# One block for prologue and mixer: parameters on turned rows, mirrored tables, magnitudes by doubling on GpSimd

## The diff under test

The two blocks become one. The parameters are first transposed on PE and then computed on 128 partitions x 64; the later part of that arithmetic (51 dependent steps) goes from VectorE to GpSimd, together with all products with the mode weights. The tables are made about the middle of a chunk: only 64 phases per mode row are computed, and cosine and sine of the other half come by mirroring and a sign. Magnitudes are made group by group on GpSimd by seven doubling products from eight powers that ScalarE computes; the product of trigonometry and magnitude stays on VectorE at full size. The step from chunk to chunk is computed once instead of being copied out of each group's tables. W and its bias are centred by a PE product with (identity - 1/256). All eight rows of x have room at once; rows 3 and 5 are normalised on GpSimd (and the last chunk of every row), 0, 1, 2, 4, 6 on ScalarE, 7 on VectorE. Core of the diff:

```diff
+HT = P // 2
...
+    ACT_ROWS, POOL_ROWS, DVE_ROWS = (0, 1, 2, 4, 6), (3, 5), (7,)
...
+            def complex_product(out_re, out_im, a, b):
+
+                do(tt(prod[:], pairs[:, a].unsqueeze(2).broadcast_to([P, 2, 2, Q]),
+                      pairs[:, b].unsqueeze(1).broadcast_to([P, 2, 2, Q]), ALU.mult))
+                do(tt(out_re, prod[:, 0, 0], prod[:, 1, 1], ALU.subtract))
+                do(tt(out_im, prod[:, 0, 1], prod[:, 1, 0], ALU.add))
+
+            def reciprocal_root(r):
+
+                pair = slice(2 * r, 2 * r + 2)
+                pool.wait_ge(var_ready, r + 1)
+                ts(nmr[:, pair], small[:, 0, pair], -0.5, None, ALU.mult).then_inc(rstd_ready, 1)
+                tt(rstd[:, pair], small[:, 3, pair], minus_half[:], ALU.pow).then_inc(rstd_ready, 1)
+                pool.wait_ge(rstd_ready, 2 * r + 2)
+                tt(nmr[:, pair], nmr[:, pair], rstd[:, pair], ALU.mult).then_inc(nmr_ready, 1)
+
+            def normalise(tiles):
+                for b, c in tiles:
+                    pool.wait_ge(nmr_ready, b // 2 + 1)
+                    last = ts(xn[:, :, c * B + b], xraw[:, b, c], rstd[:, b, c:c + 1], nmr[:, b, c:c + 1],
+                              ALU.mult, ALU.add)
+                last.then_inc(norm_pool, 1)
+
+            def magnitudes(g):
+
+                if g >= 2:
+                    pool.wait_ge(tab_done, 2 * g - 2)
+                for k in range(7):
+                    n = 2 ** k
+                    if k > 0:
+                        pool.wait_ge(mag_step, MAG_STEPS * g + k)
+                    tt(mag[:, g % 2, :, P - 2 * n:P - n], mag[:, g % 2, :, P - n:P],
+                       powers[:, k, group(g)].unsqueeze(2).broadcast_to([P, GQ, n]), ALU.mult).then_inc(mag_step, 1)
...
+            pool.wait_ge(angle_ready, 1)
+            do(ts(w[:, 16], freq[:], P / 2 - 0.5, None, ALU.mult))
...
+            pool.wait_ge(decay_ready, 2)
+            pool.wait_ge(centre_ready, 2)
+            do(ts(t1, e1, 1.0, None, ALU.add))
+            do(tt(t0, t1, th, ALU.mult))
...
+            do(ts(pairs[:, X_, 1], sn, 1.0, None, ALU.mult))
+            reciprocal_root(0)
...
+            complex_product(pairs[:, P_, 0], pairs[:, P_, 1], N_, A_)
+            for k in range(2):
+                do(tt(pairs[:, P_, k], pairs[:, P_, k], inv, ALU.mult))
+            complex_product(pairs[:, Y_, 0], pairs[:, Y_, 1], C_, P_)
+            complex_product(cw[:, 0], cw[:, 1], Y_, E_)
...
+            magnitudes(0)
+            reciprocal_root(1)
+            complex_product(pairs[:, N_, 0], pairs[:, N_, 1], Y_, E_)
+            complex_product(dd[:, 0, :, 0], dd[:, 0, :, 1], N_, W_)
...
+            complex_product(pairs[:, P_, 0], pairs[:, P_, 1], E_, E_)
+            complex_product(pairs[:, Y_, 0], pairs[:, Y_, 1], P_, X_)
+            do(tt(step[:, 0, :, 0], pairs[:, Y_, 0], powers[:, 7], ALU.mult))
...
+            assert steps[0] == LATE, steps[0]
+            kernel_weights(0)
+            normalise(tiles_of((3,), SOON))
+            reciprocal_root(2)
+            normalise(tiles_of((5,), SOON))
+            reciprocal_root(3)
+            for b in range(B):
+                normalise([(b, C - 1)])
+            kernel_weights(1)
+            magnitudes(1)
+            for g in range(2, G):
+                kernel_weights(g)
+                magnitudes(g)
...
             def trigonometry(g):
+
                 act.wait_ge(frac_step, 3 * g + 3)
+                if g >= 1:
+                    act.wait_ge(tab_done, 2 * g)
                 act.activation(re[:], im[:], ACT.Abs).then_inc(trig_step, 1)
-                act.wait_ge(trig_step, 3 * g + 1)
-                act.activation(re[:], re[:], ACT.Sin, scale=-TWO_PI, bias=sh["half_pi"][:]).then_inc(trig_step, 1)
-                act.activation(im[:], im[:], ACT.Sin, scale=TWO_PI).then_inc(trig_step, 1)
+                act.activation(trig[:, 1, :, HT:P], im[:], ACT.Sin, scale=-TWO_PI).then_inc(trig_step, 1)
+                act.activation(trig[:, 1, :, 0:HT], im[:, :, ::-1], ACT.Sin, scale=TWO_PI).then_inc(trig_step, 1)
+                act.wait_ge(trig_step, TRIG_STEPS * g + 1)
+                act.activation(trig[:, 0, :, HT:P], re[:], ACT.Sin, scale=-TWO_PI,
+                               bias=half_pi[:]).then_inc(trig_step, 1)
+                act.activation(trig[:, 0, :, 0:HT], re[:, :, ::-1], ACT.Sin, scale=-TWO_PI,
+                               bias=half_pi[:]).then_inc(trig_step, 1)
...
+            for k in range(8):
+                last = act.activation(powers[:, k], alpha[:], ACT.Exp, scale=float(2 ** k))
...
+            trigonometry(0)
+            normalise(0)
+            normalise(1)
...
+            normalise(2)
+            normalise(4)
+            act.wait_ge(w_turned, 1)
+            act.activation(sh["wp"][:, 0], ps_w, ACT.Copy, scale=W_SCALE).then_inc(w_hi, 1)
+            act.activation(sh["bias"][:], ps_bias, ACT.Copy)
+            act.activation(sh["b1"][:], ps_b1, ACT.Copy).then_inc(out_of_w, 1)
+            normalise(6)
...
+            for h in range(KD):
+                for k in range(KD):
+                    pe.matmul(ps_w[:, h], wp_raw[:, k, h * P:(h + 1) * P], centre[:, k], start=(k == 0), stop=(k == KD - 1))
...
-                tt(turns[:], tcol.unsqueeze(1).broadcast_to([P, GQ, T]),
-                   modes[:, 1, group(g)].unsqueeze(2).broadcast_to([P, GQ, T]), ALU.mult).then_inc(frac_step, 1)
+                    dve.wait_ge(trig_step, TRIG_STEPS * g)
+                tt(turns[:], tcol.unsqueeze(1).broadcast_to([P, GQ, HT]),
...
             def tables(g):
+
                 if g >= 2:
                     dve.wait_ge(y_ready, J * (g - 1))
-                for k, part in enumerate((re, im)):
-                    dve.wait_ge(trig_step, 3 * g + 2 + k)
-                    tt(tab[:, g % 2, k], part[:], mag[:, group(g)], ALU.mult).then_inc(tab_done, 1)
-
-            def carries(g):
-
-                if g >= 2:
-                    dve.wait_ge(rec_step, REC_STEPS * (g - 1))
-                dve.wait_ge(tab_done, 2 * g + 2)
-                ends = [tab[:, g % 2, k, :, P:T] for k in range(2)]
-                to = step[:, g % 2]
+                dve.wait_ge(mag_step, MAG_STEPS * g + MAG_STEPS)
                 for k in range(2):
-                    ts(to[:, k, :, k:k + 1], ends[0], 1.0, None, ALU.mult).then_inc(step_done, 1)
-                    ts(to[:, k, :, 1 - k:2 - k], ends[1], (1.0, -1.0)[k], None, ALU.mult).then_inc(step_done, 1)
+                    dve.wait_ge(trig_step, TRIG_STEPS * g + (5, 3)[k])
+                    tt(tab[:, g % 2, k], trig[:, k], mag[:, g % 2], ALU.mult).then_inc(tab_done, 1)
...
+            phases(0)
+            statistics(0)
+            dve.wait_ge(late, 6)
+            dve.reciprocal(w[:, 5], w[:, 9]).then_inc(inverse_done, 1)
+            statistics(1)
+            variance(0)
+            for r in range(1, B // 2):
+                statistics(2 * r)
+                statistics(2 * r + 1)
+                variance(r)
+            tables(0)
+            for b in DVE_ROWS:
+                normalise(b)
+            phases(1)
+            dve.wait_ge(w_hi, 1)
+            stt(out=sh["wp"][:, 1], in0=ps_w, scalar=W_SCALE, in1=sh["wp"][:, 0], op0=ALU.mult,
+                op1=ALU.subtract).then_inc(out_of_w, 1)
+            lower_k(0)
+            scaled(0)
+            lower_x(0)
+            tables(1)
+            for g in range(G):
                 if there(g + 2):
                     phases(g + 2)
-                if there(g):
-                    recurrence(g, range(1, C - 1))
+                recurrence(g)
                 if there(g + 1):
                     lower_k(g + 1)
                     scaled(g + 1)
                     lower_x(g + 1)
                 if there(g + 2):
                     tables(g + 2)
-                    carries(g + 2)
```

More of the change, by code:

```diff
@@ L20 @@
 Q = D // J
-T = P + 1
+HT = P // 2
 GQ = 8
@@ L327, in mixer_groups, with mixer @@
-def mixer_groups(nc, io, sh):
+C_ID, C_POW, C_MASK = 0, P, P + HT
+C_CEN = C_MASK + J
+C_END = C_CEN + KD * D
+def mixer(nc, io, sh):
     TERMS = ((0, 0), (0, 1), (1, 0))
@@ L344, in sem @@
             return ctx.enter_context(nc.semaphore(name))
-        turns = sb("turns", [P, GQ, T])
-        im = sb("im", [P, GQ, T])
-        re = sb("re", [P, GQ, T])
-        tab = sb("tab", [P, 2, 2, GQ, T])
-        step = sb("step", [P, 2, 2, GQ, 2])
+        logs = sb("logs", [Q, P + J])
+        par = sb("par", [Q, 4, P])
+        raw = sb("raw", [P, 2, Q])
+        ex = sb("ex", [P, 5, 2, Q])
+        w = sb("w", [P, 19, Q])
+        pairs = sb("pairs", [P, 8, 2, Q])
+        prod = sb("prod", [P, 2, 2, Q])
+        powers = sb("powers", [P, 8, Q])
+        alpha = sb("alpha", [P, Q])
+        freq = sb("freq", [P, Q])
+        local = sb("local", [P, C_END - P])
+        big = sb("big", [P, B * C * D])
+        stats = sb("stats", [P, B, C, 6])
+        small = sb("small", [P, 4, B, C])
```

(210 more changed lines are left out.)

358 lines of the change are left out of this document (90 added, 268 removed).

## What the kernel has to compute

```
x: (8, 1024, 256)                       # batch, length, channels
u  = layernorm(x)
dt = exp(log_dt);  A = -exp(log_A_real) + 1j*A_imag          # (256, 32) modes
K[d, t] = 2 Re sum_n (C[d,n] (exp(A dt) - 1)/A) exp(A dt t)  # t < 1024
y  = causal_convolution(u, K)  along the length              # the reference uses an FFT
x  = x + layernorm(gelu(y) @ W.T + b)
h  = gelu(layernorm(x) reshaped to 8 experts x 1024 tokens @ w1[e] + b1[e])
x  = x + layernorm(h @ w2[e] + b2[e])
```

## The kernel as it stood

| what | value |
|---|---|
| median time of 3 | 686.04 us |
| the profiled execution | 688.74 us |
| its span in the profile | 686.9 us |
| busy PE / VectorE (DVE) / ScalarE (ACT) / GpSimd (POOL) | 539.2 / 540.6 / 407.1 / 134.8 us |
| chain that ended last, share of PE | 28% |
| first group's state product begins | 83.06 us |

### One profiled run, no edit

How to read it: one execution, slowest core, us unless ns; L and a number is a source line. 1 busy time by engine, 2 the same in 40 slices (tenths; PEclk the granted TensorE clock), 3 DMA queues, 4 the chain that set the end, 5 groups by cost and what they waited for, 6 DMA issues and landing times. The chain is left out here.

```text
span 686.9 us, 15279 instructions
## 1 busy us (share of the span) xinstructions
PE 539.2 (78%) x6155; PEld 405.4 (59%) x6155; DVE 540.6 (79%) x1273; ACT 407.1 (59%) x625; POOL 134.8 (20%) x155
## 2 busy tenths in 40 slices
PE   0010247877888466899999999999999999999993
PEld 0000236666776443467777777777777777776673
DVE  4999679999998266677888888887888888888553
ACT  1464346676664224667667667667667767766652
POOL 0785200000000013013023023113113112122000
PEclk9999977777778767899999999999999999999998
DMA  7900045443444372220420421421411411200001
GB/s 240 290 8 0 1 125 126 126 116 86 128 103 119 81 229 74 81 93 1 128 95 32 143 81 33 152 71 33 152 72 40 145 70 62 93 9 32 31 31 61
DMA packets 71654, 61.70 MB, mean 90 GB/s; under 512 B 1632, under 2 KB 69536, under 8 KB 71584
## 3 DMA queue, kind: packets, MB, share of 16 engines
q1 hardware_dynamic: 71584, 60.73, 29.0%
HBM read 52.07 MB, written 8.65 MB: 88 GB/s over the span
## 5 line engine op out<-in xcount | busy, mean ns | idle before, releaser
L956 PE MATMUL ps_a<-hT,w 128*128 128x512 f16 x768 | 189.2, 383 | 4.0 <-ACT a L854 2.5
L973 PE MATMUL ps_f<-w,a 128*128 128x256 f16 x1536 | 187.3, 273 | 0.0
L973 PEld LDWEIGHTS ps_f<-w,a 128*128 128x128 f16 x1536 | 151.3, 98 | 28.2
L851 ACT ACTIVATE a<-ps_a,b_now 128x512 f16<-128x512 f32 x128 | 88.2, 689 | 121.6 <-PE ps_a L956 121.5
L1090 DVE TENSOR_TENSOR a<-a 128x512 f16<-128x512 f32 x128 | 87.1, 689 | 77.1 <-ACT a L854 74.5
L800 POOL TENSOR_TENSOR rstd_c<-var,minus_half_c 128x4 f32<-128x4 f32 x48 | 63.9, 1331 | 352.2 <-DVE var L1029 352.2
L956 PEld LDWEIGHTS ps_a<-hT,w 128*128 128x128 f16 x768 | 75.6, 99 | 71.0 <-issue 3.5
L854 ACT ACTIVATE a<-ps_a,b_now 128x512 f32<-128x512 f32 x128 | 87.5, 684 | 0.7 <-DVE a L1090 0.7
L477 PE MATMUL psT<-constants,tab 128*128 128x128 f32 x128 | 33.6, 414 | 66.9 <-DVE tab L572 61.3
L477 PEld LDWEIGHTS psT<-constants,tab 128*128 128x128 f32 x128 | 21.7, 208 | 73.6 <-DVE tab L572 62.5
L935 PE MATMUL ps_z<-wp,yT 128*128 128x256 f16 x384 | 52.0, 290 | 8.9 <-DVE yT L1033 4.8
(11 more groups left out here) (153 smaller groups left out, 824.5 us busy)
## 6 DMA issues: line engine op xcount, KB each, us to landing
toep<-kpad SPq DMA_DIRECT2D x8, 2048.0 KB, 9.6
w_raw<-in_L_ffn_w_dram SPq DMA_DIRECT2D x16, 1024.0 KB, 5.3
xraw<-in_L_attn_x_dram SPq DMA_DIRECT2D x8, 1024.0 KB, 11.4
xin<-in_L_attn_x_dram SPq DMA_DIRECT2D x16, 512.0 KB, 5.4
out_dram<-ff SPq DMA_DIRECT2D x16, 512.0 KB, 3.0
b<-in_L_ffn_b_dram SPq DMA_DIRECT2D x8, 128.0 KB, 4.6
kpad<-ksb SPq DMA_DIRECT2D x32, 4.0 KB
wp_raw<-in_L_attn_W_dram SPq DMA_DIRECT2D x1, 256.0 KB, 5.4
```

The source lines that it names most:

```text
L851: act.activation(a16[:, k % 2, 0, f], ps_a[:, f % A_BANKS], ACT.Gelu_apprx_tanh, scale=1.0 / W_SCALE, bias=b)
L956: last = pe.matmul(ps_a[:, f % A_BANKS], w1[:, k // 2, wk, h, f * P:(f + 1) * P], hT[:, k % 2, xk, h].rearrange("p t n -> p (t n)"), start ...
L973: last = pe.matmul(ps_f[:, r, t], a16[:, k % 2, ak, f, tokens], w2[:, k // 2, wk, f], start=(t == 0 and f == 0 and n == 0), stop=(t == 1 a ...
```

## Expected

In the loop PE's chain of work plus tables was to take over from VectorE's after 0.5 us a group, gaining 3 us over six groups; GpSimd's 56 us chain left the prologue even. Predicted 683 us, range 673 to 693.

## Measured

Change in run time: -1.1%.

The changed kernel takes 678.28 us (677.73 to 679.79), the kernel before 686.19 us in the same session: ratio 0.9887, 95% interval 0.9873 to 0.9901, a gain of 7.9 us. The forecast was 683 us: right in its direction, but less than half of the size. The profiled execution after took 678.11 us, close to its median; that of before took 688.74 us, 2.5 us above its own.

A forecast was written before the change was run, and what follows sets the result against it.

The forecast's parts named there:

- GpSimd becomes the prologue's serial chain, of 56 us: Prologue: reciprocal roots, normalising, small dependent operations, magnitudes, weights and others run serially on GpSimd, 56 us, while VectorE is relieved.
- The small steps: GpSimd's prologue chain: some 55 small dependent operations of at least 0.34 us, by estimate 22 us.
- the fourteen tiles: GpSimd's prologue chain: fourteen tiles of normalising before the last root, 0.83 us each, 11.6 us.
- the four roots: GpSimd's prologue chain: four reciprocal roots, 13.6 + 2.4 us.
- magnitudes and weights: GpSimd's prologue chain: magnitudes 4 us and weights 1.4 us.
- other small ones: GpSimd's prologue chain: other small operations, 1.4 us.
- The chain begins at about 20 us, so the first state product stays near 83 us: Prologue: begun at about 20 us, last root near 77, last rows near 83, against 83.06 us before: even.
- The tail of seven tiles: Prologue, behind GpSimd's last root: the last rows, 7 x 0.83 us, ending near 83 us.
- Small dependent GpSimd operations cost about 0.4 us each; at 0.5 the time would be about 690 us: Prologue, slower case: at 0.5 us states begin 5 to 8 us later, loop returns 3; about 690 us; slower's chance 0.37.
- The loop gives 0.5 us a group, as PE's chain through the tables takes over, 3 us in all: Mixer loop: VectorE loses about 2 us per group, but PE's chain takes over after 0.5; 6 x 0.5 = 3 us gained.
- The cycle that the forecast named: Mixer loop: PE's work plus tables, which wait for PE's read-out of the group before last; about 0.5 us shorter than VectorE's.
- Near 672 us only if PE's granted clock rises in the loop: Mixer loop, much faster case: PE's granted clock rises, so all 2 us per group count; near 672 us.

## Looking back

### Why the prediction was right in direction and wrong in size

The main cause: the change took the serial work between the last normalised row and the first state product off the path. Before, VectorE ended the last row at 66.0 us, and centring W, the change of blocks, phases, trigonometry, tables and a transposition filled 17 us until the first state product at 83.1 us. After, the last row is done only at 77.1 us, since GpSimd's chain sets it, but phases, trigonometry and tables are ready by then, W no longer stands in the way, and the product begins at 77.3 us: 5.8 us earlier. With only the order put back (first phases, trigonometry and tables behind the last row) the first state product began at 84.2 us and the kernel took 685.91 us, 0.9996 of the kernel before (0.9982 to 1.0009): without the order, all the lighter arithmetic is worth nothing that can be measured.

Behind GpSimd's last reciprocal root (71.4 us) two paths of almost the same length lead to that product: VectorE's seven tiles, to 77.1 us, and ScalarE's seven tiles, its read-out of a transposition and the next transposition on PE, to 77.3 us. With 18 of GpSimd's parameter steps moved behind the last root, VectorE's tiles took 3.8 instead of 5.7 us, and yet the product came 6.2 us behind the root, by ScalarE's path.

- *GpSimd becomes the prologue's serial chain, of 56 us.* Right, and partly by luck in its size: it ran from 15.7 to 71.4 us, 55.6 us, but its terms missed in both directions. The small steps took 27.0 us and not 22 (1.0 of it idle), the fourteen tiles 9.6 and not 11.6, the four roots 14.8 and not 16.0, magnitudes and weights 4.3 and not 5.4, and nothing came for the 1.4 us of other small ones. The tiles' price was the mean of one, 0.83 us, where neighbours overlap; the same row has 17.5 us for 24, 0.73 each. With 18 of the chain's steps moved behind the last root, the root ended 8.9 us and the first state product came 8.6 us earlier.
- *The chain begins at about 20 us, so the first state product stays near 83 us.* This is the step that failed. The chain began at 15.7 us, 4.3 us earlier; rounding its end up (20 + 56 taken as 77) cost another 1. The tail of seven tiles came out (5.8 forecast, 5.7 measured), although the price was GpSimd's and the tiles were VectorE's. The prologue, put at zero, gave -5.8 us, because the one number in its sum that no row gave, the start, was guessed late.
- *Small dependent GpSimd operations cost about 0.4 us each; at 0.5 the time would be about 690 us.* An operation on 64 elements took 0.32 to 0.37 us in most cases, and about 0.08 us lay between two, as forecast. But the seven products of 256 elements took 0.67 to 1.71 us, so that the 52 steps came to 0.5 us each on average. The time did not go to 690 us only because the chain began earlier and its other terms were cheaper.
- *The loop gives 0.5 us a group, as PE's chain through the tables takes over, 3 us in all.* The loop gave 0.1 us in all; this step failed too. A period, the time from one group's tables to the next, was 18.3 to 18.4 us before and 18.25 us on average after. VectorE's own work in it fell from 18.40 to 17.29 us, less than the 2 us forecast since 0.75 us came back: additions with both inputs in SBUF took 1.0 to 1.1 instead of 0.69 us a pair beside GpSimd's magnitudes. The other 0.96 us became a wait that the forecast had not looked for: kernel values on PE, then lower_k, scaled, lower_x and tables on VectorE, then the next transpositions on PE, a cycle of 18.25 us. The cycle that the forecast named (a group's tables wait until PE has read out those of the group before last) stood 0.4 us behind it, near its price of 0.5 us below the period before: without GpSimd's magnitudes from the third group on, the additions took 0.69 us again, the tables waited 0.41 us for PE, and the period was 17.83 us on average. With a third table buffer and tables ahead of lower_x, both cycles were cut, the period was 17.1 us and the kernel took 672.57 us, 5.7 us less than the changed kernel. The new cycle runs through PE, and its length went with PE's clock: the changed kernel's periods took 18.6 to 18.7 us where the granted clock was 0.72 to 0.73, and 17.8 to 18.3 us at 0.79 to 0.81; before, all six took 18.3 to 18.4 us at 0.72 to 0.81.
- *Near 672 us only if PE's granted clock rises in the loop.* It did not: in stretches of 20 us the granted clock is 0.74 to 0.83 there in both profiles. And 672.57 us came by another way, the third buffer and the order, with the granted clock at 0.80 in four of six periods, 0.72 and 0.90 in the other two.

By the profiles, 5.9 us of the 7.9 (5.8 in the prologue, 0.1 in the loop) are thus explained. The remaining 2 us would lie behind the mixer, in code that the change leaves alone. From the feed-forward's first transposition to the end, two profiled executions took 446.8 us (before) and 446.1 us (GpSimd's steps moved), four others 442.1 to 442.6 us. The kernel with the order put back fits this: it began the feed-forward at 241.5 us, 1.4 us later than the kernel before, needed 442.6 us for it, and yet was not slower by the medians (685.91 against 686.27 us). The granted clock differs at the hand-over. Windows of 6.5 us, 2 us behind that transposition (window, length, PE busy and instructions, granted clock, DMA share, GB/s), before, after, and with GpSimd's steps moved:

```profile
242.11:248.61 6.50, 5.17 (x24) 0.50 1.06 382
```

```profile
236.21:242.71 6.50, 4.68 (x32) 0.87 1.06 381
```

```profile
231.00:237.50 6.50, 5.21 (x24) 0.50 1.05 380
```

```profile
231.50 2.74 PE L982 MATMUL ps_z<-wp,yT 128*128 128x256 f16 x12 [0.56 <-DVE yT L1080]
```

The last line, from the timeline with GpSimd's steps moved, is the first projection at the lower of TensorE's two levels (1.2 of 2.4 GHz): 2.74 us; in the changed kernel's timeline the second one took 1.48 us. In all three, PE had stood still for 2.4 to 2.7 us ahead of the first transposition. The Trainium skill ("TensorE: Matmul & The Clock Gate", What's actually happening) says that the half rate is the default and that activity releases it; the rows agree that both levels occur, but why one execution runs at the higher level here and another not was not tried, so the cause of these 2 us stays open. Nor is it settled how much of it belongs to the medians; the profiled execution of before was 2.5 us above its median, so 4.7 - 2.5 = 2.2 us is about what the medians leave.

### What to carry to other kernels

Read a prologue backwards from the first product of the next stage: what counts is not which engine is busy, but what is still serial behind the last input; work that can be done early can be worth its whole length there, less what it adds to the chain that brings the last input (here 11.1 us of work, and 4 us added). When an engine is 95% busy in a loop, look for the second and third cycle before pricing a cut: here three of them (18.25 us by way of the kernel values, 17.83 us by PE's read-out, 17.1 us of VectorE's own work) lay within 1.2 us of one another, and the freed time became a wait until two were cut together. A start time that no row gives deserves a range of its own in the sum. And a sum that comes out is checked term by term: here errors of 5 us one way and about 6 us the other hid one another.

### What the runs showed of the hardware

GpSimd and VectorE hold each other up in both directions. In the changed kernel, while VectorE makes the first tables (two SBUF inputs), two small GpSimd operations stretch; the timeline:

```profile
42.85 2.38 DVE L568 TENSOR_TENSOR tab<-trig,mag 128x1024 f32<-128x1024 f32 x2
42.95 1.20 POOL L224 TENSOR_TENSOR nmr_x<-nmr_x,rstd 128x16 f32<-128x16 f32 x1
44.11 1.71 POOL L212 TENSOR_TENSOR prod<-pairs 128x256 f32<-128x256 f32 x1
```

With the first tables moved behind the last row, the same two took, by that kernel's timeline:

```profile
41.02 0.22 POOL L224 TENSOR_TENSOR nmr_x<-nmr_x,rstd 128x16 f32<-128x16 f32 x1
41.19 0.72 POOL L212 TENSOR_TENSOR prod<-pairs 128x256 f32<-128x256 f32 x1
```

So each is about 1 us longer, together 2.0 us beside the 2.38 us of the two table products. In the loop VectorE is the one that waits: the additions of two SBUF inputs go from 0.69 to between 1.0 and 1.1 us a pair, and back to 0.69 us without GpSimd's magnitudes, while the product beside them, which has one input in PSUM, stays at 1.08 us. The Trainium skill ("SBUF — State Buffer", Who interferes with whom) says that a VectorE instruction with two SBUF inputs contends with a GpSimd instruction that reads SBUF, and that who issues first blocks the other. The first case agrees with both (the table product begins at 42.85 us, GpSimd's operation at 42.95 us); the loop agrees with the first, and the order of the single instructions was not read there. Two SBUF tensors are not needed for it: VectorE's normalising, with one tensor as input, took 5.74 us for seven tiles beside GpSimd's normalising, and 3.82 us beside GpSimd's parameter steps, where these had been moved behind the last root.
